# Attention with the two diagonal terms mixed on VectorE, and router logits in four column strips

**Trace summary.** How to read it: one execution, slowest core, us unless ns; L and a number is a source line. 1 busy time by engine, 2 the same in 40 slices (tenths; PEclk the granted TensorE clock), 3 DMA queues, 4 the chain that set the end, 5 groups by cost and what they waited for, 6 DMA issues and landing times. The chain is left out here.

```text
span 1773.0 us, 32675 instructions
## 1 busy us (share of the span) xinstructions
PE 1484.5 (84%) x10850; PEld 1423.2 (80%) x10850; DVE 1146.8 (65%) x2961; ACT 1132.8 (64%) x2324; POOL 847.9 (48%) x1149
## 2 busy tenths in 40 slices
PE   4667760999999999399999999999818998999996
PEld 4556650988998999389999999999708888988886
DVE  3534531777776777367778878877616677776775
ACT  4667751766666667167877777877506666666664
POOL 3277774333434334234446666766752343343343
PEclk9655655999999999799999999999859999999999
DMA  9986543566666656411212322211214343443441
GB/s 363 376 294 218 170 160 119 187 207 214 193 206 206 206 191 230 130 48 37 72 61 77 94 66 73 88 52 49 67 52 126 104 123 106 137 129 101 147 129 34
DMA packets 196854, 250.09 MB, mean 141 GB/s; under 512 B 24618, under 2 KB 181976, under 8 KB 192592
## 3 DMA queue, kind: packets, MB, share of 16 engines
q1 hardware_dynamic: 169040, 204.23, 35.9%
q0 software_dynamic: 27648, 43.78, 7.1%
HBM read 128.05 MB, written 152.17 MB: 158 GB/s over the span
## 5 line engine op out<-in xcount | busy, mean ns | idle before, releaser
L796 PE MATMUL ps<-xs,ws 128*128 128x320 f32 x3072 | 465.6, 311 | 0.0
L796 PEld LDWEIGHTS ps<-xs,ws 128*128 128x128 f32 x3072 | 455.8, 189 | 0.8 <-issue 0.7
L796 PE MATMUL ps<-ws,hs 128*128 128x256 f32 x1920 | 274.2, 291 | 64.3 <-DVE hs L719 54.7
L796 PEld LDWEIGHTS ps<-ws,hs 128*128 128x128 f32 x1920 | 241.8, 191 | 87.1 <-DVE hs L719 64.7
L280 POOL DMA_INDIRECT slots<-xn,r x256 | 258.3, 1009 | 108.0 <-issue 98.8
L631 POOL DMA_INDIRECT out<-ys,oidx x160 | 162.2, 1014 | 286.0 <-DVE ys L740 246.9
L631 POOL DMA_INDIRECT x_rows<-ys,oidx x160 | 162.7, 1017 | 274.8 <-DVE ys L740 235.4
L754 DVE TENSOR_TENSOR hf<-ps,sg 128x320 f32<-128x320 f32 x256 | 125.4, 490 | 215.9 <-ACT sg L684 116.6
L684 ACT ACTIVATE sg<-ps 128x320 f32<-128x320 f32 x256 | 111.7, 436 | 124.6 <-remote 87.2
L654 ACT CAST xs<-ps 128x512 fp32r<-128x512 f32 (+1 forms) x192 | 97.8, 510 | 129.8 <-PE ps L789 129.8
L705 DVE TENSOR_TENSOR ws<-wraw,ws 128x512 fp32r<-128x512 f32 x192 | 132.7, 693 | 74.1 <-ACT ws L647 71.1
(11 more groups left out here) (108 smaller groups left out, 2629.5 us busy)
## 6 DMA issues: line engine op xcount, KB each, us to landing
slots<-zero SPq DMA_DIRECT2D x32, 1300.0 KB, 21.1
xg<-slots SPq DMA_DIRECT2D x64, 650.0 KB
x<-in_x SPq DMA_DIRECT2D x32, 512.0 KB, 5.4
x_rows<-x SPq DMA_DIRECT2D x32, 512.0 KB
wraw<-in_w_gate SPq DMA_DIRECT2D x64, 256.0 KB
wraw<-in_w_up SPq DMA_DIRECT2D x64, 256.0 KB
wraw<-in_w_down SPq DMA_DIRECT2D x64, 256.0 KB
x<-x_rows SPq DMA_DIRECT2D x32, 512.0 KB, 5.2
```

Source lines behind the costliest of these rows:

```text
L796: ins = pe.matmul(dst, left(a, k), right(b, k), start=(n == 0), stop=(n == len(terms) - 1))
```

**Old kernel.**

| what | value |
|---|---|
| time, median of 3 | 1774.76 us (1767.13 to 1778.4) |
| the profiled execution's own time | 1774.79 us |
| its span | 1773.0 us |
| TensorE busy | 1484.5 us (84%) |
| VectorE busy | 1146.8 us (65%) |
| ScalarE busy | 1132.8 us (64%) |
| GpSimd busy | 847.9 us (48%) |
| first and last diagonal matmul of attention | 779.5 and 1266.3 us |

**Task.**

```python
# attention block, on the layer-normalised x
delta, Bs, Cs, residual = split(x @ W_proj.T, 4)
delta = softplus(delta @ W_delta.T + b_delta)
dA = exp(delta * A1) * B1
dB = cumsum(delta * B1, axis=1)
uC = sum(x * Cs, axis=1)            # one row per batch
Csum = sum(Cs, axis=1)
y = dA * uC + dB * Csum + residual * D

# mixture block, on the layer-normalised x
logits = x @ w_router               # 32 experts
top1, gate = argmax / its softmax
slot = top1 * C + position          # tokens are scattered to their expert's slots
y = w_down(silu(w_gate x) * (w_up x)) per expert
x = x + 0.5 * y[slot] * gate
```

**Change tried.** u is split into its size and its sign. ScalarE takes log(max(|u|, 1e-37)) once a batch and puts it into the bias of the exponential, and the sign multiplies c. VectorE then adds c * CC to YT in place (`mix`), one step ahead of the residual. TensorE multiplies that one tile by a diagonal of signs. In both routers the logits of four tiles are computed together, with the router weights standing and the tokens moving, each tile into its own 32 partitions of a PSUM bank; ScalarE copies them to SBUF and TensorE transposes them. The row statistics get three buffers where they had two, and the choice of the expert comes one step (attention) or two steps (first routing) later.

```diff
+TINY = 1e-37
...
-                self.rb, self.nb, self.ve, self.mn = (s([P, 2, TB]) for _ in range(4))
+                self.rb, self.nb, self.ve, self.mn = (s([P, XR, TB]) for _ in range(4))
-                self.xt = s([P, 2, HC, CH, P])
+                self.xt = s([P, 2, HC, 2 * CH, P])
+                self.lt = s([P, 2, P])
...
-                    pool.wait_ge(self.ready.sem, self.ready.at(t - 1))
+                    pool.wait_ge(self.ready.sem, self.ready.at(t - 2))
...
             def act_evac(self, act, n):
+                p, o = n // 2, n % 2 * CH
                 act.wait_ge(self.turned.sem, self.turned.at(n + 1))
-                act.wait_ge(self.logits.sem, self.logits.at(n - 1))
-                act.copy(self.xt[:, n % 2].rearrange("p a b c -> p (a b c)"),
-                         ps[:, self.bt[n % len(self.bt)], :]).then_inc(self.evac.sem, 1)
+                act.wait_ge(self.raw.sem, self.raw.at(p - 1))
+                act.copy(self.xt[:, p % 2, :, o:o + CH, :],
+                         ps[:, self.bt[n % len(self.bt)], :].rearrange("p (a b c) -> p a b c", a=HC, b=CH)
+                         ).then_inc(self.evac.sem, 1)
+
+            def act_keep(self, act, p):
+                act.wait_ge(self.raw.sem, self.raw.at(p + 1))
+                act.wait_ge(self.logits.sem, self.logits.at(p - 1))
+                act.copy(self.lt[:, p % 2, :], ps[:, self.br, 0:P]).then_inc(self.kept.sem, 1)
...
-            def pe_logits(self, pe, n):
-                t = n // NC
-                pe.wait_ge(self.evac.sem, self.evac.at(n + 1))
-                if n % NC == 0:
+            def pe_raw(self, pe, p):
+                pe.wait_ge(self.evac.sem, self.evac.at(2 * p + 2))
+                pe.wait_ge(self.kept.sem, self.kept.at(p))
+                for h in range(HC):
+                    for i in range(2 * CH):
+                        ins = pe.matmul(ps[E * i:E * i + E, self.br, 0:P], WR[:, h, :], self.xt[:, p % 2, h, i, :],
+                                        start=(h == 0), stop=(h == HC - 1))
+                ins.then_inc(self.raw.sem, 1)
+
+            def pe_logits(self, pe, p):
+                t = 2 * p // NC
+                pe.wait_ge(self.kept.sem, self.kept.at(p + 1))
+                if 2 * p % NC == 0:
                     pe.wait_ge(self.shifted.sem, self.shifted.at(t + 1 - len(self.bl)))
-                for j in range(CH):
-                    k = CH * n % TB + j
-                    for h in range(HC):
-                        ins = pe.matmul(ps[:, self.bl[t % len(self.bl)], k * E:(k + 1) * E],
-                                        self.xt[:, n % 2, h, j, :], WR[:, h, :], start=(h == 0), stop=(h == HC - 1))
-                ins.then_inc(self.logits.sem, 1)
+                o = 2 * p % NC * CH * E
+                pe.transpose(ps[:, self.bl[t % len(self.bl)], o:o + P], self.lt[:, p % 2, :],
+                             IDENT).then_inc(self.logits.sem, 1)
...
-                LEAD, POST, SCATTER, BASE = 4, 9, 13, 3
+                LEAD, POST, SCATTER, BASE = 4, 11, 15, 3
...
-                POST_AT, COUNT_AT, SCATTER_AT, BASE_AT = (14, 15, 16, 19), 18, 20, 7
+                POST_AT, COUNT_AT, SCATTER_AT, BASE_AT = (15, 16, 17, 19), 19, 20, 7
...
+                    def size_bias(a):
+                        act.wait_ge(sized.sem, sized.at(a + 1))
+                        apart(act)
+                        act.activation(LB[:, a % 2, 0, :], UV[:, a % 2, 4, :], ACT.Ln).then_inc(size_links.sem, 1)
+                        act.wait_ge(size_links.sem, size_links.next())
+                        for h in range(HC):
+                            ins = act.activation(LB[:, a % 2, 1, h:h + 1], LB[:, a % 2, 0, h:h + 1], ACT.Identity,
+                                                 bias=ABD[:, h:h + 1])
+                        ins.then_inc(biased.sem, 1)
...
-                                                 bias=ABD[:, h:h + 1], scale=A1[:, h:h + 1])
+                                                 bias=LB[:, a % 2, 1, h:h + 1], scale=A1[:, h:h + 1])
...
-                        for n in range(2):
-                            for h in range(HC):
-                                ins = dve.tensor_scalar(DIAG[:, a % 2, n, h, :], IDENT, uv[:, n, h:h + 1], None, ALU.mult)
+                        dve.scalar_tensor_tensor(uv[:, 2, :], uv[:, 0, :], -1.0, uv[:, 0, :], ALU.mult, ALU.max)
+                        dve.tensor_scalar(uv[:, 5, :], uv[:, 0, :], 0.0, 2.0, ALU.is_ge, ALU.mult).then_inc(f_links.sem, 1)
...
+                        dve.tensor_tensor(uv[:, 3, :], uv[:, 1, :], uv[:, 6, :], ALU.mult).then_inc(f_links.sem, 1)
+                        for h in range(HC):
+                            ins = dve.tensor_scalar(DIAG[:, a % 2, h, :], IDENT, uv[:, 6, h:h + 1], None, ALU.mult)
...
-                        dve.wait_ge(residual_done.sem, residual_done.at(n - 1))
...
+                    def mix(n):
+                        dve.wait_ge(scanned.sem, scanned.at(n + 1))
+                        dve.wait_ge(da_done.sem, da_done.at(n + 1))
+                        apart(dve)
+                        for h in range(HC):
+                            ins = dve.scalar_tensor_tensor(YT[:, n % 2, h, :], CC[:, n % 2, h, :],
+                                                           UV[:, n // NC % 2, 3, h:h + 1], YT[:, n % 2, h, :],
+                                                           ALU.mult, ALU.add)
+                        ins.then_inc(mixed.sem, 1)
...
-                        pe.wait_ge(da_done.sem, da_done.at(n + 1))
-                        pe.wait_ge(scanned.sem, scanned.at(n + 1))
+                        pe.wait_ge(mixed.sem, mixed.at(n + 1))
...
-                            for i, src in enumerate((YT, CC)):
-                                for h in range(HC):
-                                    ins = pe.matmul(ps[:, BY, j * H + h * P:j * H + (h + 1) * P],
-                                                    src[:, n % 2, h, j * P:(j + 1) * P], DIAG[:, t % 2, i, h, :],
-                                                    start=False, stop=(i == 1 and h == HC - 1),
-                                                    skip_group_check=True)
+                            for h in range(HC):
+                                ins = pe.matmul(ps[:, BY, j * H + h * P:j * H + (h + 1) * P],
+                                                YT[:, n % 2, h, j * P:(j + 1) * P], DIAG[:, t % 2, h, :],
+                                                start=False, stop=(h == HC - 1), skip_group_check=True)
```

More of the change, by code:

```diff
@@ L168, in macaron, with __init__ @@
         class Tail:
-            def __init__(self, stack, tag, turn_banks, logit_banks, count_bank, groups, stream, slots):
-                self.bt, self.bl, self.bc = turn_banks, logit_banks, count_bank
+            def __init__(self, stack, tag, turn_banks, logit_banks, count_bank, raw_bank, groups, stream, slots):
+                self.bt, self.bl, self.bc, self.br = turn_banks, logit_banks, count_bank, raw_bank
                 self.groups, self.stream, self.slots = groups, stream, slots
@@ L193, in __init__ @@
                 self.scaled = count(f"{tag}_scaled")
-                self.normed = count(f"{tag}_normed", NC + 1)
-                self.based = count(f"{tag}_based", NC + 1)
+                self.normed = count(f"{tag}_normed", 2 * NC + 1)
+                self.based = count(f"{tag}_based", 2 * NC + 1)
                 self.turned = count(f"{tag}_turned")
                 self.evac = count(f"{tag}_evac", 2)
+                self.raw = count(f"{tag}_raw_logits", 2)
+                self.kept = count(f"{tag}_raw_kept", 1)
                 self.logits = count(f"{tag}_logits", 2)
@@ L205, in __init__ @@
                 self.carried = count(f"{tag}_carried")
-                self.ready = count(f"{tag}_slots", 2)
+                self.ready = count(f"{tag}_slots", 3)
                 self.total = sem(f"{tag}_total")
@@ L237, in pool_rstd @@
                 lo, hi = self.groups[g]
-                t, r, n = lo // NC, lo // NC % 2, CH * (hi - lo)
+                t, r, n = lo // NC, lo // NC % XR, CH * (hi - lo)
                 k = slice(CH * lo % TB, CH * lo % TB + n)
                 if lo % NC == 0:
-                    pool.wait_ge(self.ready.sem, self.ready.at(t - 1))
-                    pool.wait_ge(self.normed.sem, self.normed.at(NC * (t - 1)))
-                    pool.wait_ge(self.based.sem, self.based.at(NC * (t - 1)))
+                    pool.wait_ge(self.ready.sem, self.ready.at(t - 2))
+                    pool.wait_ge(self.normed.sem, self.normed.at(NC * (t - 2)))
+                    pool.wait_ge(self.based.sem, self.based.at(NC * (t - 2)))
                 pool.wait_ge(self.stats.sem, self.stats.at(g + 1))
@@ L290, in act_setup @@
                 self.evac.grant(act)
+                self.kept.grant(act)
                 self.normed.grant(act)
@@ L318, in act_base @@
                     x_t = self.stream.tile(CH * n + j)
```

(78 more changed lines are left out.)

11 lines of the change are left out of this document (8 added, 3 removed).

**Estimate beforehand.** TensorE paced attention (64 steps of 7.67 us, about 490 us); VectorE would take over at 7.3, about 24 us less. With routing at 0 to +5 us and experts untouched, it predicted 1753 us, range 1730 to 1774.

**Effect.** The kernel now needs 1.2% more time.

The kernel after takes 1794.44 us (median of 10 runs, 1790.22 to 1803.22), the kernel before, timed beside it, 1774.48 us (10 runs, 1767.13 to 1779.06). The ratio is 1.0118, with a 95% interval of 1.0096 to 1.0140: about 20 us slower. The forecast was 1753 us, in a range of 1730 to 1774.

What follows compares the result with a forecast made beforehand.

Steps and rivals of the forecast that it cites:

- 0 to +5 us: Routing stage: later scatters and added copies cost some us, more row-statistics buffers give some back; net 0 to +5 us.
- to gain 24 us: Attention stage: at 7.3 us a step instead of 7.67, about 24 us less over 64 steps.
- does not pace: Routing stage: TensorE, busy 28.23 of 40 us, does not set the pace there.
- The diagonal's 52 us: Attention, TensorE: dropping one of two diagonal products from the residual frees 52 us in all.
- 0.81 us a step: Attention, TensorE: half of two 0.81 us groups of diagonal matmuls goes, saving 0.81 us a step.
- I expect 7.3 us a step, as some waits on ScalarE stay: Attention: expected step time with VectorE as pacer, its need of 7.2 us plus some remaining waits on ScalarE.
- VectorE's need of 7.2: Attention: VectorE's present 6.2 us a step, with the addition and small factor operations, becomes 7.2 us.
- 0.95: Attention, VectorE: two added 128x256 operations a step, priced from a 477 ns row, cost 0.95 us.
- The strongest way to the other side: Attention: VectorE's idle waits stay, so 0.95 us tops every step, 61 us, about 1835 us; slower by over 1%: 0.10.
- some 0.3 us a step: Attention, TensorE: logits as four strips of 32 columns save some 0.3 us a step if the strips overlap.
- no change in the experts: Expert stages: untouched by the change.

**Why the prediction was wrong.**

**The main cause of the loss is the first routing stage, and it was priced wrongly.** The prediction gave it "0 to +5 us"; it measured +23.0 (299.0 to 322.0 us), which is more than the whole loss of 20 us. With the old routing stage put back and the new attention kept, the kernel took 1777.8 us against 1777.91 before, a ratio of 0.9992. Measured against the forecast, attention misses by 25.7 us: it was to gain 24 us and took 1.7 us more.

What the routing stage lost is 21.4 us in the start of the last batch's scatters: 5.6 us because the batch ahead of it ended later, and a wait of 16.19 us in which GpSimd, which had scattered without a break before, stood waiting for slot numbers. They were late because TensorE's signals were late. Matmuls that ended at 253.04 and 255.03 us were answered by ScalarE at 268.09 and 276.49, in the midst of a run of GpSimd scatters that lasted from 245.94 to 279.30. Stopping GpSimd ahead of the 7th batch's scatters until the last logits were there made the signals arrive 1.5 us after the last scatter, and shortened the stage by 12.0 us to 310.0, though GpSimd itself stood still for 6.37 us. So the lateness hangs on the run of scatters; that is shown, and with it at least 12.0 of the 23.0 us. What inside the chip holds the signals is not shown, nor why some signals in such a run come on time: in the kernel before, the last one, 24 us into the run, came within 0.3 us.

Why did it not hurt before? There the last logits were computed from 249.06 to 252.5 us and their signal came 1.5 us late, and a later signal, 4.9 us late, hid behind scatters that were still to be done. The change touched both protections. It made the path longer in handovers: turn, copy, strips, copy, transpose instead of turn, copy, logits. And the last row norms come 6 us later (253.7 instead of 247.5 us). The candidates for those 6 us are the added copies (8.5 us of ScalarE in 32 operations) and longer waits for row buffers (40.1 instead of 27.0 us), since the scatters were put two steps back; these were not tried apart.

The step that failed: routing was judged by TensorE's busy share, 28.23 of 40 us, "does not pace". That is true and beside the point. The stage ends with GpSimd's scatters, and what mattered was how much slack the chain of signals ahead of the last batch had. It was 4 us (slots ready at 269.94, needed at 274.05), which the trace of the kernel before showed, and which the prediction didn't look for.

**The diagonal's 52 us brought nothing.** The prediction took 0.81 us a step off TensorE because TensorE was busy in all of its time, and then let VectorE set the pace. The TensorE time did go: with the addition alone, TensorE was busy 343.73 instead of 380.00 of 380 us. The stage didn't get shorter: 585.6 against 584.9 us. VectorE became the busiest engine, but it does not pace by its work alone: with the whole change it is idle in 42 of 380 us. What closes under the old limit is a loop of waits, as far as the waits show from ScalarE's exponentials through VectorE's addition and TensorE's residual back to VectorE's update of `x`, with the row norms in ScalarE's queue. The second failed step is "I expect 7.3 us a step, as some waits on ScalarE stay": it allowed 0.1 us of waits above VectorE's need of 7.2. Measured, from the first cumulated sum to the last, were 6.9 us a step of need and 0.8 us of waits, 7.72 in all. So the need was a little too high, although the two operations took 1.07 us and not 0.95, and the waits were too low by a factor of eight.

**The strongest way to the other side did not come true either.** It had the whole 0.95 us on top of each step, 61 us. Leaving the addition out of the changed kernel took 23.8 us off the attention stage: some 40% of it is on the path. That attention came out level is a coincidence: TensorE's work paced the step before, at 7.68 us, and the loop with the addition in it paces it after, at 7.72, and 7.70 without the strips.

**What was right.** The strips' "some 0.3 us a step" measured 0.31, where the addition is not there: with the strips alone in attention, the stage took 564.8 instead of 584.9 us and the kernel 1758.83 against 1777.94 us, ratio 0.9891. With the addition there, they brought nothing (585.6 without, 586.6 with them). The forecast of no change in the experts held within their spread of 436.1 to 444.5 us.

**What stays open.** With the addition left out, a step took 7.30 us, with TensorE busy 335 and VectorE 315 of 380 us. Which link holds it there was not settled; moving ScalarE's exponentials ahead of the row norms, with the addition in, took 8.1 us off the stage, so that link is a part of the loop. The granted clock in attention fell from 1.00 to 0.96 once TensorE idled there; with the addition alone TensorE idled 36 us at 1.00 and the stage gained nothing, so there, at least, the clock isn't what ate the gain.

**What to carry to other kernels.**

A full engine is only the first limit: before counting on its saved time, work out what the next loop of waits needs, with the waits: here VectorE was busy 89% of the time when the stage stopped getting shorter. Where a stage ends in a long serial tail on one engine, look for the slack with which its last input arrives (4 us here); beyond that slack a longer chain of handovers was paid in full here, although the engines that it runs on stood idle. And a change that is worth having in one stage (−20 us in attention) may be a loss in another that shares its code (+23 us in routing), so time the stages apart.

**What the runs showed of the hardware.**

- TensorE's signals to ScalarE came 15.0, 21.5 and 4.7 us after the ends that the profile gives the matmuls, while GpSimd issued indirect scatters back to back, one every 1.28 us (0.98 busy and 0.30 between). In runs of eight scatters, in both kernels, late signals arrived some 1.4 us after the run's end, from matmuls that ended 6 us or more into it; with GpSimd made to wait in the midst of the long run at the end of routing, 1.5 us after its last scatter. Without that wait two arrived in the midst of the long run. Some signals in such runs came on time: one within 0.3 us, 24 us into a run of the kernel before, and two within 0.5 us, 6.7 and 10 us into the run after that wait. In these stretches no signal of ScalarE, VectorE or GpSimd was seen to be late, and in the attention of both kernels, where the scatters stand apart, none of TensorE.
- Four strips of 32 columns took 0.64 us for 16 instructions at full granted clock, 3.0 times as fast as the same logits in the old form (0.97 us for 8 instructions, half as many logits). At a granted clock of 0.50 (1.2 instead of 2.4 GHz), after 22 us of idle time, the same 16 took 1.08 us.
